# Early loads reordered, more idle products ahead of the first tile, and the base bias moved from GpSimd to DVE

## What was changed

The load of tile 2 of x moves to directly behind that of tile 1. `lora_b0` goes ahead of three small loads, the adapter numbers go behind the base bias, and the loads of the shared down weights and of two gate-up weights go into the loop over the steps. 20 idle products run in place of 12. The addition of the base bias to a tile of x moves from GpSimd to DVE, into the step after the tile's turn, behind the low half of the routed weights.

```diff
@@ -31,7 +31,7 @@
 U = 4
 V = 8
 FLIGHT = 4
-WARM = 12
+WARM = 20
 ROW = R + 4
 A_COL, W_COL, T_COL = R, R + 1, R + 2
 PADS = (1 + U) * P
@@ -255,23 +255,19 @@
 
             sp.wait_ge(w_in[0], 16)
             sp.dma_start(xt[:, 1, :], xr[P:2 * P, :]).then_inc(x_in[1], 16)
-            sp.dma_start(adapter_i[:, :], adapters).then_inc(s["small_in"], 16)
+            sp.dma_start(xt[:, 2, :], xr[2 * P:3 * P, :]).then_inc(x_in[2], 16)
             sp.dma_start(base_b_sb[:, :], base_b.rearrange("(a d) -> a d", a=1).broadcast_to([P, D]))\
                 .then_inc(s["small_in"], 16)
+            sp.dma_start(lb0_sb[:, :], lora_b0).then_inc(s["lb0_in"], 16)
+            sp.dma_start(adapter_i[:, :], adapters).then_inc(s["small_in"], 16)
             sp.dma_start(bias_sb[:, :], bias1.rearrange("(a d) -> a d", a=1).broadcast_to([P, E1]))\
                 .then_inc(s["small_in"], 16)
             sp.dma_start(batch_i[:, :], batch_adapters.rearrange("(a d) -> a d", a=1).broadcast_to([P, BATCH]))\
                 .then_inc(s["small_in"], 16)
-            sp.dma_start(lb0_sb[:, :], lora_b0).then_inc(s["lb0_in"], 16)
             sp.dma_start(aa_sb[:, :, :], adapter_a).then_inc(s["aa_in"], 16)
             sp.dma_start(g1_sb[:, :, :], gate1).then_inc(s["aa_in"], 16)
             sp.dma_start(stage[0][:, :, :], gate_up[FOLDS[0]]).then_inc(st_in[0], 16)
             sp.dma_start(ab_sb[:, :, :], adapter_b).then_inc(s["ab_in"], 16)
-            sp.dma_start(wsh_raw[:, :, :], down[:, E1 * IC:NE * IC, :]).then_inc(s["wsh_in"], 16)
-            sp.dma_start(xt[:, 2, :], xr[2 * P:3 * P, :]).then_inc(x_in[2], 16)
-            sp.wait_ge(s["base_lo"], KC)
-            sp.dma_start(stage[1][:, :, :], gate_up[FOLDS[1]]).then_inc(st_in[1], 16)
-            sp.dma_start(stage[2][:, :, :], gate_up[FOLDS[2]]).then_inc(st_in[2], 16)
 
             def store(t):
                 sp.wait_ge(s["o1_ready"], t + 1)
@@ -289,6 +285,12 @@
                     if t >= U:
                         sp.wait_ge(s["x1_ready"], t - U + 1)
                     sp.dma_start(xt[:, t % U, :], xr[t * P:(t + 1) * P, :]).then_inc(x_in[t % U], 16)
+                if step == 0:
+                    sp.dma_start(wsh_raw[:, :, :], down[:, E1 * IC:NE * IC, :]).then_inc(s["wsh_in"], 16)
+                    sp.wait_ge(s["base_lo"], KC)
+                    sp.dma_start(stage[1][:, :, :], gate_up[FOLDS[1]]).then_inc(st_in[1], 16)
+                if step == 2:
+                    sp.dma_start(stage[2][:, :, :], gate_up[FOLDS[2]]).then_inc(st_in[2], 16)
                 if step == 1:
                     sp.wait_ge(s["pad_ready"], 2)
                 if 1 <= step <= 4:
@@ -386,13 +388,6 @@
                     pool.wait_ge(s["yT_mm"], t - 1)
                 pool.tensor_tensor(bd[:, t % 2, :, :], wrow[:, t % U:t % U + 1, :].broadcast_to([P, BPT, SEQ]),
                                    diag[:, :, :], ALU.mult).then_inc(s["bd_ready"], 1)
-
-            def with_bias(t):
-                if t == 0:
-                    pool.wait_ge(s["small_in"], 16 * 4)
-                pool.wait_ge(s["yT_mm"], t + 1)
-                pool.tensor_tensor(xt[:, t % U, :], xt[:, t % U, :], base_b_sb[:, :], ALU.add)\
-                    .then_inc(s["xb_ready"], 1)
 
             def scatter(t):
                 if t == 0:
@@ -431,8 +426,6 @@
                 t = step + 3
                 if tile(t):
                     gather(t)
-                if tile(step):
-                    with_bias(step)
                 t = step + 2
                 if tile(t):
                     block_diagonal(t)
@@ -932,6 +925,13 @@
             dve.tensor_copy(tri_r[:, :], tri[:, :]).then_inc(s["t_step"], 1)
             dve.tensor_copy(ones_r[:, :], ones[:, :]).then_inc(s["t_step"], 1)
             dve.wait_ge(s["t_step"], 7)
+
+            def with_bias(t):
+                if t == 0:
+                    dve.wait_ge(s["small_in"], 16 * 4)
+                dve.wait_ge(s["yT_mm"], t + 1)
+                dve.tensor_tensor(xt[:, t % U, :], xt[:, t % U, :], base_b_sb[:, :], ALU.add)\
+                    .then_inc(s["xb_ready"], 1)
 
             def later_inputs():
                 dve.wait_ge(s["lb0_in"], 16)
@@ -1111,6 +1111,7 @@
                     shared_z(step - 3)
                 if step >= 1:
                     low_hw(step - 1)
+                    with_bias(step - 1)
                 if step >= 3:
                     shared_low(step - 3)
                 if step >= 4:
@@ -1136,6 +1137,7 @@
 
             sum_x1(NT - 2)
             low_hw(NT - 1)
+            with_bias(NT - 1)
             routing(NT, NT - 4, NT - 5)
             sum_x1(NT - 1)
             ranked(NT - 4)
```

## The program it belongs to

```
y  = einsum('bct,bcd->bdt', x, W[itok_B_0_15])
x  = x + y @ W_base.T + b_base + lora_top2of8(y)
q  = (x @ B[itok_B_3_7].T) @ A[itok_B_3_7].T
x  = x + shared_ffn(q) + routed_ffn_top4of16(q)
```

## Where the time went without the edit

| what | before |
|---|---|
| median time of 3 runs | 770.68 us (770.33 to 771.88) |
| the profiled execution's own time | 774.25 us |
| its span in the profile | 772.4 us |
| TensorE busy | 725.3 us (94%) |
| DVE busy | 481.7 us (62%) |
| GpSimd busy | 457.1 us (59%) |
| of that, 32 bias additions on GpSimd | 41.0 us, 1282 ns each |
| a DVE addition of 128x512 f32 (line 1085) | mean 687 ns |

### Its profile

One profiled execution on the slowest core, in us unless ns is written; L12 is line 12 of the kernel. 1 busy time (PEld: TensorE's weight loads), 2 busy tenths in 40 slices (PEclk: granted clock), 3 DMA queues, 4 the chain that ended last, 5 costly groups with the idle time before them and its releaser, 6 DMA issues.

```text
span 772.4 us, 19550 instructions
## 1 busy us (share of the span) xinstructions
PE 725.3 (94%) x4299; PEld 614.6 (80%) x4300; DVE 481.7 (62%) x1863; ACT 347.3 (45%) x965; POOL 457.1 (59%) x398
## 2 busy tenths in 40 slices
PE   7899999999999999999969998999999999999990
PEld 6688797888879788887538887888888888888880
DVE  4376676767667576657629755666666666666650
ACT  3232233323323233222129755666666666666560
POOL 6441864766557575554706638687746686864584
PEclk9899999999999999999989999999999999999995
DMA  6684431514323133138725749899868998996696
GB/s 204 228 291 158 122 115 49 156 40 144 114 76 125 34 116 114 38 123 273 272 73 61 100 52 136 111 139 138 107 80 101 124 125 111 134 112 84 79 139 86
DMA packets 67604, 94.35 MB, mean 122 GB/s; under 512 B 30432, under 2 KB 33120, under 8 KB 65376
## 3 DMA queue, kind: packets, MB, share of 16 engines
q0 software_dynamic: 26224, 40.65, 38.9%
q1 hardware_dynamic: 41328, 53.08, 22.6%
HBM read 39.63 MB, written 54.07 MB: 121 GB/s over the span
## 4 chain that ended last, share of the span: by engine, by line
PE 70%; DMA 14%; DVE 5%; issue 4%; ACT 3%; POOLq 2%; SPq 1%; POOL 0%; DVEq 0%; ACTq 0%
PE bank L638 67%; DMA out<-y_sb,tok_i 12%; PE bank L691 1%; PE bank L855 1%; POOLq L456 1%; DMA xt<-in_x 1%; DMA wrow<-in_cond_w,cond_row 1%; DVE z_lo L893 1%; DVE wd_lo L893 1%; DVE x L1051 1%; DMA row_t<-q_rows 0%; DVE z L1062 0%; ACT m_all L484 0%; DVE sg L1057 0%; ACT x1T L504 0%
## 5 line engine op out<-in xcount | busy, mean ns | idle before, releaser
L465 POOL DMA_INDIRECT out<-y_sb,tok_i x143 | 234.0, 1636 | 147.8 <-issue 62.0
L404 POOL DMA_INDIRECT q_rows<-rows,slot_i x128 | 126.5, 988 | 127.4 <-issue 108.3
L638 PEld LDWEIGHTS bank<-qxT,m_tile 128*128 128x128 f32 x1144 | 148.7, 192 | 23.2 <-issue 12.9
L638 PE MATMUL bank<-qxT,m_tile 128*128 128x128 f32 x1144 | 152.6, 276 | 5.4 <-ACT qxT L606 2.8
L630 ACT ACTIVATE y_sb<-bank,row_t 128x512 f32<-128x512 f32 x143 | 98.4, 688 | 94.5 <-PE bank L638 83.9
L638 PE MATMUL bank<-wd_hi,z_hi 128*128 x286 | 124.6, 436 | 0.0
L638 PE MATMUL bank<-wd_lo,z_hi 128*128 x286 | 112.9, 395 | 0.0
L638 PE MATMUL bank<-wd_hi,z_lo 128*128 x286 | 111.6, 390 | 0.0
L1203 DVE TENSOR_TENSOR z<-sg,bank 128x256 f32<-128x256 f32 x143 | 60.1, 420 | 50.5 <-ACT sg L594 50.1
L893 DVE TENSOR_TENSOR z_lo<-z,z_hi 128x256 fp32r<-128x256 f32 x175 | 75.2, 430 | 8.4 <-ACT z_hi L516 8.4
L594 ACT ACTIVATE sg<-bank 128x256 f32<-128x256 f32 x143 | 55.0, 385 | 31.8 <-PE bank L638 27.9
(11 more groups left out here) (159 smaller groups left out, 1377.6 us busy)
## 6 DMA issues: line engine op xcount, KB each, us to landing
stage<-in_gate_up SPq DMA_DIRECT2D x17, 1024.0 KB, 7.5
xt<-in_x SPq DMA_DIRECT2D x32, 256.0 KB, 2.9
out<-x SPq DMA_DIRECT2D x32, 256.0 KB, 3.3
wd_raw<-in_down SPq DMA_DIRECT2D x16, 512.0 KB, 6.1
q_rows<-pad_big SPq DMA_DIRECT2D x16, 330.0 KB, 5.0
row_t<-q_rows SPq DMA_DIRECT2D x143, 10.0 KB, 3.9
out<-y_sb,tok_i POOLq DMA_INDIRECT x143, 5.6
q_rows<-rows,slot_i POOLq DMA_INDIRECT x128, 2.9
```

The source lines that it names most:

```text
L404: pool.indirect_dma_start(out=q_rows, out_offset=bass.IndirectOffsetOnAxis(ap=slot_i[:, t % U, k:k + 1], axis=0), in_=rows[:, t % U, k, :] ...
L465: pool.indirect_dma_start(out=out, out_offset=bass.IndirectOffsetOnAxis(ap=tok_i[:, p:p + 1], axis=0), in_=y_sb[:, p, :], in_offset=None, ...
L638: return pe.matmul(o, lhsT, rhs, start=start, stop=stop)
```

## A guess before measuring

It took the first half, to about 360 us, as bound by TensorE, with time to gain only at the start. 4.4 + 2.4 + 1.0 - 0.6 (fold) - 0.6 (bias) is 6.6 us, giving 764.0 us, 8 times in 10 between 760.5 and 768.5.

## On the chip

The edit saved 1.3% of the run time.

The kernel with the change takes 760.36 us (median of 4 runs, 757.74 to 763.37) against 770.5 us before (769.9 to 771.88); the ratio is 0.9867 with a 95% interval of 0.9828 to 0.9906. It is 10 us faster, and just outside the forecast range at its low end.

A forecast was written before the change was run, and what follows sets the result against it.

The forecast's parts named there:

- The wait of TensorE for tile 2 vanishes: At the start, after tile 1's routing product: TensorE's 4.36 us wait for tile 2 of x should vanish, 4.4 us gained.
- The clock comes back: After that wait: the half-speed work (granted clock 0.66 from 20 to 30 us) should vanish, worth 2 to 3 us.
- Eight more idle products save about 1 us: Before the first turn: eight more products fill the gap, may delay that turn some 0.2 us, save about 1 us net.
- The first fold waits 0.6 us for its weights: The fold of the first gate-up weights is reached earlier and may wait for its 1 MB, a guessed 0.6 us loss.
- The bias costs DVE 0.6 us over all tiles: Base bias on DVE, between low hw and low z: about 0.69 us a tile, just about hidden; 0.6 us allowed overall.
- GpSimd is off the path and gains nothing there: Taking the base bias addition off GpSimd was claimed to gain nothing, as that engine is off the path.

## Review

### Why the prediction was too cautious

The main cause of the gain is the order of the early loads. With the loads put in the new order alone the kernel took 765.4 us, a ratio of 0.9908 (0.9886 to 0.9931): 6 to 7 of the 10 us (771.54 us before on that chip). Most of the rest comes from taking the addition of the base bias off GpSimd; that alone gave 768.53 us, a ratio of 0.9964 (0.9947 to 0.9981). The eight added idle products alone gave nothing (0.9997).

I forecast 764.0 us (760.5 to 768.5), and 760.36 us was measured. In the traces the start, up to TensorE's first product of step 2 (33.59 us before, 25.01 us after), gained 8.58 us where my terms for the wait, the clock, the idle products and the fold came to 7.2 us. The stretch from there to the first down product of shared tile 29, late in the first half, gained 3.08 us where I had a loss of 0.6 us for the bias. So the bias is the larger miss, 3.7 of 5.1 us. Point by point:

- The wait of TensorE for tile 2 vanishes, 4.4 us. This held, with 4.51 us. The reason given, that tile 2 goes out beside tile 1, was half of it. With only that load moved and the other loads as before, the wait passed on to tile 3, whose load stood behind 2.5 MB of weights: its turn waited 2.43 us, the granted clock from 30 to 40 us was 0.66, and in that trace step 3 came only 0.9 us earlier than in the kernel before, not 8.6 us. The rest of the new order keeps the gain; in it the weights go behind tile 3, and the order of the small loads, which changes with it, was not tried apart.
- The clock comes back, 2 to 3 us. This held: 2.69 us, with a granted clock of 1.00 from 20 to 30 us instead of 0.66.
- Eight more idle products save about 1 us. In the whole change TensorE's first product of step 1 comes 1.38 us earlier. Alone they saved nothing, since the wait for tile 2 grew from 4.36 to 5.42 us and took it all. With the loads in the new order and the bias on GpSimd, step 2 came at 26.36 us with twenty products and at 28.30 us with twelve, 0.42 us of it by an earlier first turn; the times, 763.99 and 765.4 us, are too close to price them.
- The first fold waits 0.6 us for its weights. It did not. In the run with all loads but that of tile 2 left in the old order it did wait, 0.81 us; that the loads which now go out later are what it would have shared the DMA engines with is my reading.
- The bias costs DVE 0.6 us over all tiles. With the addition left out altogether, that stretch, from step 2 to shared tile 29, took 330.70 us, against 332.13 us with it on DVE: the cost is 1.4 us, more than I allowed.
- GpSimd is off the path and gains nothing there. This is the step that failed. From 40 to 350 us GpSimd's addition ended no wait of TensorE or of DVE, but while it ran DVE stood still inside some of its own instructions: in the kernel before one z_lo (the low half of the shared feed-forward's z) of 29 took 1.79 us instead of 0.42 to 0.49 us, beside an addition of 1.28 us, and TensorE waited 0.84 us for it. Such a hold counts as DVE's busy time, so no view of waits names that addition. On GpSimd the same additions cost 4.5 us (335.21 against 330.70 us), so the move gains 3.1 us where I had a loss of 0.6 us. The move alone, with the old start, shortened this stretch just as much (332.19 us), so it is not the earlier start that did it. In step 19, at whose start a wd_lo (the low half of an expert's down weights) was held, all four kernels with the addition on GpSimd took 14.34 us, the three with it on DVE 13.18 to 13.19 us. At the start the move gives 1 us more once the loads are early: with the addition on GpSimd the matrix for tile 2 stood behind it, and step 2 came at 26.36 us instead of 25.01 us (of which 0.28 us is a later first turn in that run).

By these two stretches the change gains 11.66 us in all; 10.1 us of it show in the times, and the difference is within the spread of the second half, whose code is the same and which took 373 to 378 us in the eight traces of these kernels.

The Trainium skill has the rule that the rows show, on its page "SBUF — State Buffer", section "Who interferes with whom": DVE and GpSimd share a pair of ports under an exclusive lock, and a DVE instruction with two SBUF inputs contends with a GpSimd instruction that reads SBUF, one with at most one SBUF input outside the two-port modes does not. The trace agrees: z_lo and wd_lo, with both inputs in SBUF, grew from 0.42 to 1.79 us and from 1.22 to 2.26 us beside GpSimd's addition, while the sum x, with one of its inputs in PSUM, took 0.68 to 0.69 us in all 30 rows from 40 to 360 us, 12 of them beside an addition. The score, one SBUF input but a tensor_scalar, which the page lists among the operations that can take both ports, fell from 338 to 166 ns in the mean. The rows also show how long the hold is: z_lo ended 0.28 us and the two wd_lo 1.09 and 1.10 us after the addition, so most of their usual 0.42 and 1.22 us lies behind it. Which instruction came first the rows don't settle, as that z_lo is recorded 0.23 us ahead of the addition. The lock itself is not a row of the profile; that it, and nothing else that GpSimd does, holds DVE is inferred from these overlaps and from the runs with the addition moved.

### What to carry to other kernels

Before calling an engine off the path, compare each group's longest and shortest instruction of the same form on its neighbours: an instruction that is stretched, not waiting, is invisible in the waits. When a load is brought forward, ask which load inherits its place; a wait removed at one tile can come back at the next one, and here it cost the clock besides (0.66 granted over the ten microseconds). A gain ahead of a fixed arrival is worth nothing until that arrival moves, as the eight added idle products showed: alone they gave nothing.

### What was not expected of the hardware

The hold works both ways. While DVE's wd_lo ran its 2.26 us in the kernel before, GpSimd's small product for the block-diagonal matrix took 1.46 us, against about 0.45 us in most other tiles. It does so without the addition too: with the whole change two such products took 1.49 us, each beside a wd_lo that took its usual 1.22 us and had started 0.04 us before.

The first turn waits for a gather whose landing varies: it started between 9.37 and 10.16 us in eight traces. With twelve idle products it took 1.13 us after a gap of 1.86 us and 1.85 us after gaps of 2.43 and 2.77 us; with twenty the gap was 0.22 to 1.22 us, and it took 1.13 us each time.
